# The turn of a group's row maxima, placed behind the tenth step's scores and products with V, and its split at the end of that step

## The chip, the cores and the metric

One core of one Trainium2 chip runs the whole program. The metric is the device time of one execution in microseconds; the figure for a kernel is the median of its runs. TensorE (PE) multiplies matrices, VectorE (DVE) reduces and combines, ScalarE (ACT) takes exponentials and copies, GpSimd (POOL) does elementwise work and indirect transfers, and SyncE (SP) issues most of the transfers (DMAs). Each engine works through its own list of instructions in order; semaphores tie them together.

## The reference, cut to what matters

The input x is 4 sequences of 1024 tokens with 256 numbers each. The program computes

```python
x = x + 0.5 * ffn(layernorm(x))          # 8 experts, top 2, capacity 512
x = x + attention(layernorm(x))
x = x + 0.5 * ffn(layernorm(x))
# attention, 16 heads of 16, RoPE on q and k:
scores = einsum('bhqd,bhkd->bhqk', q, k) / sqrt(16)
scores = scores + causal                 # -1e9 above the diagonal
attn = softmax(scores, axis=-1)
out = einsum('bhqk,bhkd->bhqd', attn, v)
out = out.transpose(0, 2, 1, 3).reshape(B, S, 256) @ wo + bo
```

The change is in the attention. The softmax subtracts each row's maximum before it takes the exponential.

## The kernel before, in words

The first expert stage takes roughly the first third of the time, the attention follows (about 620 to 1305 us of the span), the second expert stage is last.

**Groups and steps.** The attention works on one sequence (batch `b`) after the other, and in each on four groups `g` of four heads (`GH = 4`). A group has `NP_ = 12` steps, one for each pair of a half `c` of the queries (512 columns) and a tile `j` of 128 keys that the causal mask leaves; a batch has 48 steps. Inside a group, a step's number `p` runs from 0 to 11, so that the tenth step is `p == 9`. The tenth steps of a batch are its steps 9, 21, 33 and 45, counted from zero; the last one is the 46th. The loop over the batches is preceded by a part that prepares batch 0 (the first group's maxima are turned there, outside of the changed functions), and followed by one that finishes the last.

**A step on each engine.** For each of four heads PE computes a score tile (`score_pe`, L998, with the mask at L1001), ACT takes its exponential out of one of two banks into `PR` (`exp_act`, L1011), and after the second head's score PE computes the four heads' products of the *previous* step with V (`value_pe`, L1026). A score waits for its bank, so for the exponential two scores ahead.

**The maxima.** The scores are computed with the negative row maxima already inside: each group's `STQ` has three extra rows (`STACK:ROWS`), which hold the maximum split into three bf16 parts. So the maxima of a group have to be known before its first score. They are computed one group ahead, between the scores: `max_pe` (L936, the mask at L940) computes a unit of scores into one of three banks, and `max_dve` (L951) reduces it into `MX`. The units begin in steps 10 and 11 of the group before the previous one (`MAX_FIRST = -2`) and end in step 8 (`MAX_LAST = 8`). Step 9 has none. At the end of step 8, `max_join_dve` (L958) joins the two halves. In step 9, `max_turn_pe` (L971) transposes `MX` into bank 7, and `max_split_dve` (L980, L982, L984, L986, L988) splits it into the three parts `M3`. Then SP (`maxrow_sync`) writes `M3` to DRAM (`max_rows`, L871), waits for it, and reads it back in another order into the rows of `STQ` (L873). The next group's first score waits for that:

```python
if p == 0 and h == 0:
    pe.wait_ge(at["m_row"], 16 * (4 * b + g + 1))
```

**The stacks.** `STQ` and `STK` hold the parts of q and k of one group, in two buffers. `next_stack_sync` loads each in two halves of 12 transfers (L865): the first half after the eight first steps of the group that uses the buffer now, the second at the end of that group. On SP's queue the two transfers of the maxima stand between the two halves; stores of q and k parts of the next batch (`part_sync`, L847) stand among them in the second and third group. The first maximum unit of each half (L936) waits for its loads.

**Other work in the steps.** Each step may have a job of PE for the previous batch (output turns, the projection `proj`, the turns, logits and ranks of the next expert stage) or for the next batch (`turn_qkv`, the projections `qk` and `v`). `LAST_JOBS` and `NEXT_JOBS` give their steps: proj in steps 8 to 11, `qk` in steps 17, 19, ... 31, `v` in 18, 20, 22, 24, the turns of the expert stage in 33 to 36, the rank in 44. PE does a job at the end of its step; a job of PE waits until the previous one's bank is read. DVE does its part one step later, behind the first head's reductions: `v_dve` (L831) adds V's bias, `proj_dve` (L1074) adds a projection to `X`, `choice_dve` and `slot_dve` (L375 to L408) route the tokens. At the end of a step DVE has further work in `side_dve`, such as `low1_dve` (L812), and the outputs of a half (`out_dve`, L1056, L1059), in steps 3 and 7 of a group.

Of the kernel before, what the change touches and what calls it, by code (L numbers as in the profile page):

```python
# [64 lines left out]
MAX_FIRST, MAX_LAST = -2, 8  # L65
# [51 lines left out]
def build(nc, x, wq, bq, wk, bk, wv, bv, wo, bo, router_w, w1, w2, fbias, consts, rope, out):  # L117
    ctx = ExitStack()
    with ctx:
# [783 lines left out]
        def after(b, g, n):  # L903

            return (b, g + n) if g + n < NG else (b + 1, g + n - NG)
# [16 lines left out]
        def max_ends(b, step, pre, at_piece):  # L922

            g, p = divmod(step, NP_)
            return [after(b, g, 1)] if p == at_piece and (g + 1 < NG or pre) else []

        def max_pe(pe, b, g, n):
            heads, q, c, cols = MAXP[n]
            i = (4 * b + g) * MAX_N + n
            if n in (0, MAX_EARLY):  # L930
                pe.wait_ge(at[f"stk_in{g % 2}{int(n > 0)}"], (2 * b + g // 2 + 1) * STACKED)
            pe.wait_ge(at["mx_red"], i + 1)
            o = MAXB[n % 3][:, 0:len(heads) * cols].rearrange("p (h n) -> p h n", n=cols)
            diag = q // 4 == c
            for k, h in enumerate(heads):
                ins = nc.tensor.matmul(o[:, k, :], STQ[g % 2][0:STACK, h, q * P:q * P + P], STK[g % 2][0:STACK, h, c * C:c * C + cols],  # L936
                                       start=(k == 0), stop=not diag and k == len(heads) - 1, skip_group_check=True)
            if diag:
                mask = MASK16[:, :].unsqueeze(1).to_broadcast([P, len(heads), P])
                ins = nc.tensor.matmul(o[:, :, cols - P:cols], ID16[:, :], mask, start=False, stop=True, skip_group_check=True)  # L940
            ins.then_inc(at["mx_ps"], 1)
# [11 lines left out]
        def max_join_dve(dve, b, g):  # L953

            u = 4 * b + g
            dve.wait_ge(at["mx_red"], 3 + (u + 1) * MAX_N)
            a, c = (MX[:, i, 0:GH * TPB].rearrange("p (h q) -> p h q", h=GH)[:, :, 4:8] for i in range(2))
            nc.vector.tensor_tensor(a, a, c, ALU.max).then_inc(at["m_link"], 1)  # L958
# [9 lines left out]
        def max_turn_pe(pe, b, g):  # L968
            pe.wait_ge(at["m_link"], 4 * b + g + 1)
            pe.wait_ge(at["b7_free"], b7_use(b, g, "m") + 1)  # L970
            nc.tensor.transpose(B7[:, 0:P], MX[:, 0, :], ident).then_inc(at["m_done"], 1)  # L971
# [59 lines left out]
        def outputs(b, step, lag, prev):  # L1031

            g, p = divmod(step - lag, NP_)
            if g < 0:
                return [(b - 1, NG - 1, 1)] if p == NP_ - 1 and prev else []
            return [(b, g, 0)] if p == 3 and g < NG else [(b, g, 1)] if p == NP_ - 1 and g < NG else []
# [133 lines left out]
        def groups_pe(pe, b, prev, pre):  # L1170
            before = None
            for step in range(STEPS):
                pieces = max_pieces(b, step, pre)
                for h in range(GH):
                    score_pe(pe, b, step, h)
                    if h == 0:
                        for u in max_ends(b, step, pre, MAX_LAST + 1):
                            max_turn_pe(pe, *u)
                    if h == 1:
                        if step:  # L1180
                            value_pe(pe, b, step - 1)
                        elif prev:
                            value_pe(pe, b - 1, STEPS - 1)
                    for piece in of_head(pieces, h):
                        max_pe(pe, *piece)
                for u in outputs(b, step, PE_LAG, prev):
                    out_pe(pe, *u)
                for job in jobs(b, step, prev, pre):
                    job_pe(pe, *job, before)
                    before = job  # L1190
            if before is not None:
                pe.wait_ge(*released(*before))
# [12 lines left out]

        def groups_dve(dve, b, prev, pre):
            for step in range(STEPS):
                for u in max_ends(b, step, pre, MAX_LAST + 1):
                    max_split_dve(dve, *u)
                pieces = max_pieces(b, step, pre)  # L1210
                for h in range(GH):
                    for piece in of_head(pieces, h):
                        max_dve(dve, *piece)
                    if h == 0:
                        for job in jobs(b, step - 1, prev, pre):
                            job_dve(dve, *job)
                    if h == 1 and step == 0:
                        v_copy_dve(dve, b, prev)
                for u in max_ends(b, step, pre, MAX_LAST):
                    max_join_dve(dve, *u)  # L1220
                for u in outputs(b, step, DVE_LAG, prev):
                    out_dve(dve, *u)
                side_dve(dve, b, step, prev, pre)
# [333 lines left out]
```

## Time and profile before

| What | us |
|---|---|
| median of 3 runs | 1780.99 (1773.23 to 1782.94) |
| the profiled execution, its own time | 1773.86 |
| its span, first to last instruction | 1772.1 |
| PE busy / DVE busy / ACT busy / POOL busy | 1513.9 / 1104.0 / 786.1 / 722.4 |
| mean granted TensorE clock | 0.929 of full speed |

All times of the profile are counted from the start of the span. Busy time of an engine is the time in which one of its instructions ran, waiting not counted; PEld is PE's loading of weights, which overlaps its matmuls. A wait is named by the instruction that waited and the instruction that released it.

### The profile page before, as it was taken

The numbers are of one execution on the slowest core, as the hardware profiler recorded it, in microseconds if no ns is written. First come the engines' busy times: TensorE is split into PE (matmuls) and PEld (weight loads), VectorE is DVE, ScalarE is ACT, GpSimd is POOL, SyncE is SP. The second block draws the span as 40 slices with busy tenths as digits, with TensorE's granted clock in tenths as the row PEclk, the third lists the DMA queues.
The fourth block names the chain that finished last, engine by engine and source line by source line (L and its number), as shares of the span: only waits on it lengthen the run. The fifth ranks groups of instructions, "written<-read, shape, count | busy, mean of one in ns | idle before, by whom it ended". The sixth has DMA issues, their size and how long they took to land. (4 is left out here: it accounts for less than half of the span.)

```text
span 1772.1 us, 29482 instructions
## 1 busy us (share of the span) xinstructions
PE 1513.9 (85%) x10048; PEld 1089.5 (61%) x10048; DVE 1104.0 (62%) x2542; ACT 786.1 (44%) x1693; POOL 722.4 (41%) x629
## 2 busy tenths in 40 slices
PE   3528999999983789999989998999963999999996
PEld 3427888888972334435544553453433988888895
DVE  5653444555534868878988798878544555455552
ACT  1122444444422155665666555666632344444441
POOL 2673455555525303500450335031034455555563
PEclk9759999999996689999999999999985999999998
DMA  9337333443214401221122302131013434433441
GB/s 332 124 104 228 91 89 94 95 95 71 45 22 142 125 21 38 90 68 44 36 75 66 117 28 83 56 116 49 26 48 107 108 95 95 95 89 89 95 95 63
DMA packets 129690, 157.18 MB, mean 89 GB/s; under 512 B 15419, under 2 KB 118405, under 8 KB 129488
## 3 DMA queue, kind: packets, MB, share of 16 engines
q1 hardware_dynamic: 104016, 121.70, 21.8%
q0 software_dynamic: 24192, 33.69, 9.9%
q8 instruction: 51, 0.84, 0.2%
q10 hardware_dynamic: 1392, 0.63, 0.2%
q14 instruction: 39, 0.32, 0.1%
HBM read 92.45 MB, written 68.85 MB: 91 GB/s over the span
## 5 line engine op out<-in xcount | busy, mean ns | idle before, releaser
L1011 ACT ACTIVATE PR<-bank 128x512 f32<-128x512 f32 (+3 forms) x768 | 349.9, 491 | 211.5 <-PE bank L1001 156.4
L951 DVE TENSOR_REDUCE MX<-bank 128x1 f32<-128x512 f32 (+3 forms) x608 | 365.6, 654 | 75.1 <-PE bank L940 45.4
L668 POOL DMA_INDIRECT token_sum<-YS,GOAL x120 | 202.2, 1685 | 315.5 <-ACT YS L557 265.8
L582 DVE CAST HH<-GE 128x512 fp32r<-128x512 f32 x256 | 116.3, 454 | 341.2 <-ACT GE L539 338.4
L499 PE MATMUL bank<-W2H,HH 128*128 128x256 f32 x1024 | 292.0, 285 | 20.2 <-DVE HL L584 20.2
L539 ACT ACTIVATE GE<-bank 128x512 f32<-128x512 f32 x256 | 152.3, 600 | 340.6 <-PE bank L486 319.9
L499 PE MATMUL bank<-W2L,HH 128*128 128x256 f32 x1024 | 291.1, 284 | 0.0
L499 PE MATMUL bank<-W2H,HL 128*128 128x256 f32 x1024 | 290.0, 283 | 0.0
L998 PE MATMUL bank<-STQ,STK 99*128 99x512 bf16 (+3 forms) x768 | 247.8, 334 | 17.9 <-ACT PR L1011 13.7
L936 PE MATMUL bank<-STK,STQ 96*128 96x512 bf16 (+3 forms) x768 | 237.1, 346 | 19.5 <-DVE MX L951 14.4
L499 PEld LDWEIGHTS bank<-W2H,HH 128*128 128x128 f32 x1024 | 194.3, 190 | 34.6 <-issue 18.4
L499 PEld LDWEIGHTS bank<-W2H,HL 128*128 128x128 f32 x1024 | 194.0, 189 | 7.4
L417 POOL DMA_INDIRECT expert_rows<-XN,SLT x112 | 117.1, 1045 | 193.0 <-DVE XN L408 153.5
L499 PEld LDWEIGHTS bank<-W2L,HH 128*128 128x128 f32 x1024 | 194.0, 189 | 0.0
L584 DVE TENSOR_TENSOR HL<-GE,HH 128x512 fp32r<-128x512 f32 x256 | 187.8, 734 | 8.8
L936 PEld LDWEIGHTS bank<-STK,STQ 96*128 96x128 bf16 x768 | 68.5, 100 | 173.1 <-DVE MX L951 100.0
L486 PE MATMUL bank<-XEH,W1H 128*128 128x512 f32 x512 | 166.5, 407 | 3.4 <-DVE XEL L471 3.4
L1026 PE MATMUL bank<-PR,V 128*32 128x512 f32 (+3 forms) x1536 | 167.0, 507 | 0.5 <-ACT PR L1011 0.5
L486 PE MATMUL bank<-XEL,W1H 128*128 128x512 f32 x512 | 163.0, 399 | 0.0
L486 PE MATMUL bank<-XEH,W1L 128*128 128x512 f32 x512 | 161.3, 396 | 0.0
L998 PEld LDWEIGHTS bank<-STQ,STK 99*128 99x128 bf16 x768 | 76.2, 100 | 110.1 <-ACT PR L1011 69.7
L606 POOL TENSOR_TENSOR W2L<-WRAW,W2H 128x256 fp32r<-128x256 f32 x112 | 105.6, 942 | 44.4 <-ACT W2H L519 44.1
(144 smaller groups left out, 2325.3 us busy)
## 6 DMA issues: line engine op xcount, KB each, us to landing
WRAW<-in_L_ffn_w_dram SPq DMA_DIRECT2D x32, 1024.0 KB, 9.1
XR<-expert_rows SPq DMA_DIRECT2D x32, 518.0 KB, 4.5
qk_parts<-PT SPq DMA_DIRECT2D x32, 384.0 KB, 2.6
STQ<-qk_parts SPq DMA_DIRECT2D x192, 64.0 KB, 2.3
STK<-qk_parts SPq DMA_DIRECT2D x192, 64.0 KB, 2.3
expert_rows<-ZERO SPq DMA_DIRECT2D x16, 518.0 KB, 11.9
token_sum<-X SPq DMA_DIRECT2D x8, 1024.0 KB, 10.4
X<-in_L_attn_x_dram SPq DMA_DIRECT2D x4, 1024.0 KB, 16.3
```

The lines of the kernel that those rows point to most:

```text
L417: nc.gpsimd.indirect_dma_start(out=xe[:, :], out_offset=bass.IndirectOffsetOnAxis(ap=slt[:, c * TPB + t:c * TPB + t + 1], axis=0), in_=xn[ ...
L486: ins = nc.tensor.matmul(UP[f % 4][:, :], w[:, d, cols], a[k][:, d, :], start=(i == 0), stop=(i == len(ops) - 1))
L499: ins = nc.tensor.matmul(o, h[:, f % 4, rows], w[:, f, :], start=(f == 0 and t % 2 == 0 and i == 0), stop=(f == NF - 1 and i == 2), skip_g ...
L539: nc.scalar.activation(GE[:, f % 2, :], UP[f % 4][:, :], ACT.Gelu_apprx_tanh).then_inc(s["gelu"], 1)
L582: nc.vector.tensor_copy(HH[:, f % 4, :], GE[:, f % 2, :]).then_inc(s["h_hi"], 1)
L584: nc.vector.tensor_tensor(HL[:, f % 4, :], GE[:, f % 2, :], HH[:, f % 4, :].bitcast(F32), ALU.subtract).then_inc(s["h_lo"], 1)
L668: nc.gpsimd.indirect_dma_start(out=acc[ph][:, :], out_offset=bass.IndirectOffsetOnAxis(ap=GOAL[:, k, t:t + 1], axis=0), in_=YS[k][:, t, :] ...
L936: ins = nc.tensor.matmul(o[:, k, :], STQ[g % 2][0:STACK, h, q * P:q * P + P], STK[g % 2][0:STACK, h, c * C:c * C + cols], start=(k == 0), ...
L951: nc.vector.tensor_reduce(rows, o, AX.X, ALU.max).then_inc(at["mx_red"], 1)
L998: ins = nc.tensor.matmul(STB[n % 2][:, 0:cols], STK[g % 2][0:ROWS, h, j * P:j * P + P], STQ[g % 2][0:ROWS, h, q0:q0 + cols], start=True, s ...
L1011: nc.scalar.activation(PR[:, n % (2 * GH), 0:cols], STB[n % 2][:, 0:cols], ACT.Exp, scale=SCORE_SCALE).then_inc(at["exp"], 1)
L1026: ins = nc.tensor.matmul(PVB[32 * h:32 * h + 32, off:C], V[:, j, (g * GH + h) * VW:(g * GH + h) * VW + 32], PR[:, (step * GH + h) % (2 * G ...
```

## The change

On PE, the turn of the maxima leaves the place behind the first head's score of the tenth step and goes behind all four scores, the maximum units and the products with V, ahead of the step's output turn and jobs. On DVE, the split leaves the start of the step and goes behind the step's jobs and the join, ahead of the outputs and the side work. The turn and the split themselves, and SP's queue, stay as they are.

```diff
--- before.py
+++ after.py
@@ -1173,9 +1173,6 @@
                 pieces = max_pieces(b, step, pre)
                 for h in range(GH):
                     score_pe(pe, b, step, h)
-                    if h == 0:
-                        for u in max_ends(b, step, pre, MAX_LAST + 1):
-                            max_turn_pe(pe, *u)
                     if h == 1:
                         if step:
                             value_pe(pe, b, step - 1)
@@ -1183,6 +1180,8 @@
                             value_pe(pe, b - 1, STEPS - 1)
                     for piece in of_head(pieces, h):
                         max_pe(pe, *piece)
+                for u in max_ends(b, step, pre, MAX_LAST + 1):
+                    max_turn_pe(pe, *u)
                 for u in outputs(b, step, PE_LAG, prev):
                     out_pe(pe, *u)
                 for job in jobs(b, step, prev, pre):
@@ -1205,8 +1204,6 @@
 
         def groups_dve(dve, b, prev, pre):
             for step in range(STEPS):
-                for u in max_ends(b, step, pre, MAX_LAST + 1):
-                    max_split_dve(dve, *u)
                 pieces = max_pieces(b, step, pre)
                 for h in range(GH):
                     for piece in of_head(pieces, h):
@@ -1218,6 +1215,8 @@
                         v_copy_dve(dve, b, prev)
                 for u in max_ends(b, step, pre, MAX_LAST):
                     max_join_dve(dve, *u)
+                for u in max_ends(b, step, pre, MAX_LAST + 1):
+                    max_split_dve(dve, *u)
                 for u in outputs(b, step, DVE_LAG, prev):
                     out_dve(dve, *u)
                 side_dve(dve, b, step, prev, pre)
```

## Rows read from the trace of the kernel before

**Rows 1.** The page: span; part 1, busy us (share) xinstructions.
```profile
span 1772.1 us, 29482 instructions
...
PE 1513.9 (85%) x10048; PEld 1089.5 (61%) x10048; DVE 1104.0 (62%) x2542; ACT 786.1 (44%) x1693; POOL 722.4 (41%) x629
```

**Rows 2.** Busy time by stretches, attention stage, sum over four stretches.
```profile
sum 685.00, PE 630.53 PEld 311.76 DVE 536.17 ACT 417.99 POOL 178.06; mean PE 157.63 PEld 77.94 DVE 134.04 ACT 104.50 POOL 44.51
```

**Rows 3.** Waits from 620 to 1310 us: us in total, times, longest.
```profile
PE bank L971 <- DVE MX L958: 11.0, 12, 1.8
...
DVE M L980 <- PE bank L971: 8.0, 16, 0.8
```

**Rows 4.** Timeline, batch 0, steps 9 to 12: start us, us, engine, instruction.
```profile
655.48 0.34 PE L998 MATMUL bank<-STQ,STK 99*128 99x384 bf16 x1
...
656.48 0.17 DVE L958 TENSOR_TENSOR MX<-MX 128x16 f32<-128x16 f32 x1
...
656.71 0.33 PE L971 MATMUL bank<-KC,MX 128*128 128x128 f32 x1 [0.83 <-DVE MX L958]
...
656.87 0.33 PE L998 MATMUL bank<-STQ,STK 99*128 99x384 bf16 x1
...
657.07 0.28 DVE L980 TENSOR_SCALAR M<-bank 32x128 bf16<-32x128 f32 x1 [0.42 <-PE bank L971]
...
658.26 0.21 DVE L988 CAST M<-MR 32x128 bf16<-32x128 f32 x1
...
658.65 0.43 SPq L871 DMA_DIRECT2D max_rows<-M  x1
...
660.54 0.25 SPq L873 DMA_DIRECT2D STQ<-max_rows  x1
...
660.60 0.40 PE L936 MATMUL bank<-STK,STQ 96*128 96x128 bf16 x4
...
664.00 0.38 PE L998 MATMUL bank<-STQ,STK 99*128 99x512 bf16 x1
```

**Rows 5.** Timeline, start of the loop.
```profile
622.93 0.32 SPq L873 DMA_DIRECT2D STQ<-max_rows  x1
...
625.19 0.61 PE L998 MATMUL bank<-STQ,STK 99*128 99x512 bf16 x1 [1.91 <-DMA STQ<-max_rows]
```

**Rows 6.** Timeline, third groups' tenth steps and on, batches 0 and 1.
```profile
752.55 0.27 SPq L873 DMA_DIRECT2D STQ<-max_rows  x1
...
756.05 0.38 PE L998 MATMUL bank<-STQ,STK 99*128 99x512 bf16 x1
...
921.40 0.48 ACT L1011 ACTIVATE PR<-bank 128x384 f32<-128x384 f32 x1
...
922.20 0.33 PE L971 MATMUL bank<-KC,MX 128*128 128x128 f32 x1 [1.84 <-DVE MX L958]
...
923.91 0.33 PE L998 MATMUL bank<-STQ,STK 99*128 99x384 bf16 x1
...
926.03 0.27 SPq L873 DMA_DIRECT2D STQ<-max_rows  x1
...
930.45 0.38 PE L998 MATMUL bank<-STQ,STK 99*128 99x512 bf16 x1
```

**Rows 7.** Timeline, jobs of PE in tenth steps, batches 0 and 1.
```profile
701.56 0.33 PE L971 MATMUL bank<-KC,MX 128*128 128x128 f32 x1 [0.23 <-DVE MX L958]
...
703.36 0.30 SPq L871 DMA_DIRECT2D max_rows<-M  x1
...
704.05 0.73 PE L756 MATMUL bank<-XTH,WH 128*128 128x512 f32 x2 [0.39 <-DVE VN L831]
...
704.81 0.25 SPq L873 DMA_DIRECT2D STQ<-max_rows  x1
...
825.18 0.51 PE L756 MATMUL bank<-WH,XTH 128*128 128x256 f32 x2 [0.33 <-DVE X L1074]
```

**Rows 8.** Timeline, batch 1, 46th step and the start of batch 2.
```profile
963.65 0.17 DVE L958 TENSOR_TENSOR MX<-MX 128x16 f32<-128x16 f32 x1
...
965.58 0.27 DVE L375 COPY TOT<-bank 128x128 f32<-128x128 f32 x1
...
969.76 0.25 DVE L408 SCALAR_TENSOR_TENSOR XN<-EW,RS 128x8 f32<-128x8 f32 x2
...
970.96 1.11 POOL L417 DMA_INDIRECT expert_rows<-XN,SLT  x1 [35.35 <-DVE XN L408]
...
971.20 0.78 SPq L865 DMA_DIRECT2D STQ<-qk_parts  x2
...
971.49 0.38 PE L998 MATMUL bank<-STQ,STK 99*128 99x512 bf16 x1
...
973.93 2.78 SPq L865 DMA_DIRECT2D STK<-qk_parts  x6
...
979.48 0.39 PE L936 MATMUL bank<-STK,STQ 96*128 96x512 bf16 x1 [0.45 <-DMA STK<-qk_parts]
```

## Prediction, made before the changed kernel was run

> **What bounds the kernel now.** I read the page's head first [rows 1]. Its own execution took 1773.86 us beside a span of 1772.1 us; the median of the three plain runs shown is 1780.99 us, so I make the sum against 1773.86 and carry the difference over to the median. TensorE (PE) is busy 1513.9 us, VectorE (DVE) 1104.0 us. Then the table by stretches, for the attention stage alone [rows 2]: of the 685 us from 620 to 1305 us PE is busy 630.5 and DVE 536.2. So PE sets the pace, and the whole stage holds only 54.5 us in which it stands still. The two expert stages around it are not touched.
>
> Then the list of waits of the same stretch [rows 3]. PE waits 11.0 us, in 12 places, for the join (L958) before it may turn the row maxima (L971). DVE waits 8.0 us in 16 places for that turn. Of the 16 turns one lies ahead of the loop and is unchanged; 15 are moved, three of them without a wait. 11.0 us is all that the wait in front of the turn can give, 0.62% of the time.
>
> Last the timeline, site by site. A typical place is the one at 656.7 us [rows 4]. PE has the first score of the tenth step at 655.48, would be free at about 655.88, and stands still 0.83 us because the turn is next in its order and DVE joins only at 656.48 to 656.65. Then come the turn, the second score at 656.87, the products with V, the third and the fourth score. ScalarE (ACT) runs out of scores at the same moment. DVE splits from 657.07 to 658.47 and SP sends two transfers of maxima, at 658.65 and 660.54; the next group's first score, at 664.00, needs the second to have landed.
>
> **How much later the maxima may come.** The only place where PE really waited for them is the start of the loop [rows 5]: issue 622.93, score 625.19, so 2.26 us from the second issue to the score; I call it 2.3. Between the second issue and the next group's first score lie 3.46 us at 656.7 us [rows 4], so the spare time there is 1.2 us. The three other bare places and the two at the end of a batch have 3.5 to 4.0 us. At the three in a batch's third group it is 3.5, 4.4 and 4.4 us ([rows 6] has the first two). The other six have full jobs of PE in between and over 7 us; lateness costs them nothing.
>
> **The change, part by part.** No instruction is removed or added: 15 turns, 15 times five DVE instructions and 15 pairs of transfers, all as before. What moves is the order.
>
> (a) The turn behind the scores. At 656.7 us [rows 4] the second score could go at about 656.0 instead of 656.87 and all behind it 0.85 us sooner: third score 657.3, fourth 657.55, turn 657.8. The split begins 0.36 us after a turn begins (656.71 to 657.07), so at 658.15: 1.08 us later than before. So there the maxima come 1.1 us later while PE wants them 0.85 us sooner, against 1.2 us of spare time. The next score comes earlier only by the smaller of 0.85 and 1.2 - 1.1, so by 0.1 us. The first product of step eleven (L936 at 660.60) needs the stack whose loads SP issues until the first transfer of maxima at 658.65, and if these land 1.9 us behind, it stays where it is as well. For the four bare places (three as this one, one with 4.0 us and 0.65 us of gain, another held at 0.3): 0.1 + 0.1 + 0.3 + 0.65 = 1.2 us.
>
> (b) Three places with a wait of 1.84 us (748.7, 922.2, 1103.2), where DVE is late by one step's side work [rows 6]. The second score can go at once; the third and fourth then hang on ACT, which has its first exponential done at 921.88. The fourth comes at 922.4 instead of 923.91, the turn at 922.65 instead of 922.20 (again 0.36 us ahead of the split); PE is 1.35 us ahead after it and the split 0.45 us late. With 4.4 us of distance (926.03 to 930.45) the spare time is 2.1 and the whole 1.35 stays, twice; at 748.7 the spare 1.2 - 0.57 leaves 0.63 us, and I count 0.9, because a later wait for the stack there shrinks. Sum 3.6 us.
>
> (c) Jobs of PE and DVE in the same step. At three places (701.6, 870.1, 1049.3) DVE adds V's bias behind the split and PE waits 0.39 us for it, at three (822.8, 1002.0, 1182.5) it adds a projection behind the split and PE waits 0.33 [rows 7]. Now that DVE work comes ahead of the split, so these waits go; with 0.23 us in front of the turn at the first three (701.56) and some 0.1 us of order I count 0.75 and 0.4 us each: 2.25 + 1.2 = 3.45 us.
>
> (d) Step 46 of the batches 1 and 2 (963.9 and 1144.8 us) [rows 8]. Here DVE's job of the tenth step is slot_dve, which runs from 965.58 to 970.01, 4.43 us, behind the split. Now the split stands behind it. Join done 963.82, slot_dve 963.85 to 968.28, split until 969.7 instead of 965.65: 4 us later. First transfer 969.75, second 1.6 to 1.9 behind it, 971.5, landed for PE at 973.8; the score stands at 971.49. So 2.3 us are lost there, and with some crowding by GpSimd's scatters I count 2.4. Queued behind the late transfers on SP's queue is the second half of the next stack: 971.7 instead of 971.20, covered because PE is later still, and its old wait of 0.45 us at 979.48 goes. On DVE the reductions behind the pair begin at 969.9 as before. GpSimd gets its routing 1.7 us earlier, for nothing. Cost: 2 x 2.4 - 0.45 = 4.35 us.
>
> If nothing covered the moved jobs, (c) would give nothing, and if the maxima were never late, (a), (b) and (d) would give all of the 11.0. The bounds of the one price that the trace shows only once, issue to score: from below 1.5 us, the least distance between the two issues of a pair (703.36 to 704.81 in [rows 7]; up to 2.2 us among the 16), from above 3.2 us, last stack issue of 976.28 to the product at 979.48 [rows 8], which ran beside other transfers. I take 2.3, the same transfer itself.
>
> The Trainium skill, "DMA: Bandwidth & Descriptors", section "Anatomy of one DMA", gives about 2.0 us of fixed cost for one transfer. Two of them by that page are 4.0 us; the rows have 1.89 + 2.26 = 4.15, so by the page (d) would cost 0.3 us less in all. Its "Rules for kernel authors" advise issuing a transfer early and waiting late; this change issues later, so that rule speaks for the second rival below; the 1.2 us of spare time [rows 4, 5] bear it out in part.
>
> Sum: 1.2 + 3.6 + 3.45 - 4.35 = 3.9 us less, 0.22%. 1773.86 - 3.9 = 1770.0 for the profiled execution, 1780.99 - 3.9 = 1777.1 for the median.
>
> **The rivals.** What tells from no change here is about 0.5%, 9 us: the three runs alone spread 9.7 us.
>
> *All the waits go.* The maxima land in 1.5 us after the issue, the stack is no limit, so (a) gives 4 x 0.83, (b) 3 x 1.5, (c) its 3.45, and (d) costs 2 x 1.6 less 0.45: 8.5 us, 1772.5. For it: the first transfers of the pairs land as early as 1.45 us after their issue. Against: the one clean row says 2.3. To pass 9 us, (d) would have to cost nothing too. Chance 0.14.
>
> *The maxima become the bound.* The row-max chain is late at every short distance, because transfers land 3.2 us after their issue: (a) -0.8 three times and -0.25, (b) -0.3 at one place and 1.35 twice, (d) 2 x 3.3: -2.65 + 2.4 + 3.45 - 6.6 = -3.4, so 1784.4, slower than before. For it: at step 46 GpSimd's scatters start at 970.96 [rows 8], just where the transfers now go. Against: the other places are quiet. It decides from about 2.8 us of landing on. Chance 0.18.
>
> *Nothing moves.* What PE gains in front of the turn it waits again at the next exponential or reduction, and (d) is covered by a part of the same: 1781. Against it: at that moment ACT has no score left to work on [rows 4], so it is no limit. Chance 0.14.
>
> Forecast 0.54; its own range 1774 to 1780.
>
> **How the numbers follow.** Forecast 1777.1. All three rivals lie within 8 us of it, and the runs before spread from 1773 to 1783, so the range is 1769.5 to 1785. Faster by over 0.5%: the first rival with luck, 0.09. Slower by over 0.5%: the second with a worse (d), 0.04. Within: 0.87.
>
> **What would show it.** No wait of L971 for L958 (11.0 us gone) and DVE's 8.0 us for the turn smaller. The split some 1.1 us later against its group's steps, and 4 us later in step 46. The first score of batches 2 and 3 (L998) waiting 2 to 2.5 us for max_rows. The waits of L756 for VN and X (0.39, 0.33) gone. PE's standstill in the stage about 50 us instead of 54.5. The prediction is wrong if L998 waits for max_rows in all short places for over 1 us, or not even in step 46, or if PE's waits for reductions (L936) grow by what L971 lost.

## The result and the profile after

The changed kernel took 1767.97 us (median of 4 runs, 1766.14 to 1772.03), the kernel before, in the same comparison, 1779.27 us (4 runs, 1773.23 to 1782.94). The ratio is 0.9942, with an interval of 0.9913 to 0.9970: faster by some 10 us. The forecast was 1777.1 us, the range 1769.5 to 1785, and faster by over 0.5% had a chance of 0.09. With more runs the difference became smaller (0.9967 and 0.9960 in two comparisons of 12 runs, below). Three executions in the series below (6121, 3982 and 1848 us) stood far above all others of their kernel and are left out of the medians. The profiled execution took 1772.03 us, 1.8 us less than that of before.

The page's head of the changed kernel, which answers to [rows 1]. The busy times over the whole span have stayed.

```profile
span 1770.3 us, 29482 instructions
...
PE 1514.2 (86%) x10048; PEld 1089.3 (62%) x10048; DVE 1104.1 (62%) x2542; ACT 785.8 (44%) x1693; POOL 723.1 (41%) x629
```

Its table by stretches for the attention stage, as in [rows 2]. PE stands still 685.00 - 634.19 = 50.8 us instead of 54.5.

```profile
sum 685.00, PE 634.19 PEld 313.73 DVE 535.73 ACT 419.36 POOL 181.22; mean PE 634.19 PEld 313.73 DVE 535.73 ACT 419.36 POOL 181.22
```

Its waits from 620 to 1310 us, to be read against [rows 3]: the 11.0 us in front of the turn (L971) are gone. Instead DVE waits 15.6 us for the turn where it waited 8.0, PE waits 14.4 us for reductions (L936, 11.7 before) and at five places for the next group's maxima (4.8 and 2.5; one of the five is the start of the loop, as before, with 2.0 us).

```profile
DVE M L980 <- PE bank L971: 15.6, 13, 1.5
...
PE bank L936 <- DVE MX L951: 14.4, 23, 2.2
...
PE bank L756 <- DVE VN L831: 5.5, 4, 2.5
PE bank L998 <- DMA STQ<-max_rows: 4.8, 4, 2.2
PE bank L936 <- DMA STK<-qk_parts: 3.1, 5, 0.9
PE bank L998 <- issue: 2.5, 1, 2.5
```

The timeline of the first tenth step, which answers to [rows 4] (the stage begins 2.17 us earlier here).

```profile
653.07 0.17 DVE L958 TENSOR_TENSOR MX<-MX 128x16 f32<-128x16 f32 x1
...
654.18 0.33 PE L998 MATMUL bank<-STQ,STK 99*128 99x384 bf16 x1
...
654.40 0.28 PE L971 MATMUL bank<-KC,MX 128*128 128x128 f32 x1
...
654.72 0.28 DVE L980 TENSOR_SCALAR M<-bank 32x128 bf16<-32x128 f32 x1 [1.48 <-PE bank L971]
...
656.76 0.40 PE L936 MATMUL bank<-STK,STQ 96*128 96x128 bf16 x4 [0.33 <-DMA STK<-qk_parts]
...
657.61 0.25 SPq L873 DMA_DIRECT2D STQ<-max_rows  x1
...
660.16 0.38 PE L998 MATMUL bank<-STQ,STK 99*128 99x512 bf16 x1
```

The turn stands behind the fourth score and DVE waits 1.48 us for it. From the second transfer of maxima (657.61) to the next group's first score (660.16) there are 2.55 us; there were 3.46.

**A measure by group.** Each of the fifteen groups of the loop whose tenth step has a turn is measured from the first score of its ninth step to the first score of the next group: "the last four steps". The first eight steps are not changed by the edit, but they are not all equal. Six groups (the second ones, batch 0's third and batch 1's first) take the same to 0.05 us in all 18 profiles. Others wait for a stack for a while (batch 0, fourth: 24.7 to 24.9 us before, 24.3 to 24.5 after). And in the third and fourth groups of batches 1 and 2 the granted clock falls in most profiles, whatever the kernel: batch 1's third group takes 34.0 us where it stays full and up to 38.8 where it falls. Here (batch, group) and us:

```
term       group   before   after   forecast   measured
(b)        0,2     12.95    11.57   -0.9       -1.38
           1,2     13.83    12.08   -1.35      -1.75
           2,2     13.82    12.08   -1.35      -1.74
(c) 10th   1,0     16.14    15.55   -0.4       -0.59
           2,0     16.15    15.54   -0.4       -0.61
           3,0     16.14    15.54   -0.4       -0.60
(c) 22nd   0,1     16.58    15.48   -0.75      -1.10
           1,1     16.66    17.31   -0.75      +0.65
           2,1     16.66    17.31   -0.75      +0.65
(a)        0,0     11.86    11.43    }         -0.43
           0,3     11.86    11.95    } -1.2    +0.09
           3,1     11.86    12.26    } in all  +0.40
           3,2     11.32    11.14    }         -0.18
(d)        1,3     12.17    14.37   +2.4       +2.20
           2,3     12.17    14.10   +2.4       +1.93
sum                210.17   207.71             -2.46
```

### The profile page after: what moved, and what is told of

Its sections match the earlier page's. It is cut to its first block and busy times, and to the rows that moved or that the text cites. A ratio compares the mean times of both kernels' runs of the same rounds, so it can differ in the third digit from the quotient of the medians.

```text
span 1770.3 us, 29482 instructions
## 1 busy us (share of the span) xinstructions
PE 1514.2 (86%) x10048; PEld 1089.3 (62%) x10048; DVE 1104.1 (62%) x2542; ACT 785.8 (44%) x1693; POOL 723.1 (41%) x629
## 5 line engine op out<-in xcount | busy, mean ns | idle before, releaser
L936 PE MATMUL bank<-STK,STQ 96*128 96x512 bf16 (+3 forms) x768 | 237.0, 346 | 22.9 <-DVE MX L951 17.5
L936 PEld LDWEIGHTS bank<-STK,STQ 96*128 96x128 bf16 x768 | 68.4, 99 | 177.8 <-DVE MX L951 104.2
```

## The experiments

Each was compared with the kernel before on the same chip. The sums that the expectations name run in part over sixteen groups, with an unchanged one of 8.04 us; the sums told beside them are of fifteen. A group is named by batch and number, so that (1,1) is the second group of batch 1.

### The changed kernel once more

No edit.

> The changed kernel once more, unchanged, beside the kernel before. Theory S (schedule): what the reordering gives is what the last four steps of the 15 groups show in the two profiles, 2.2 us in the sum and some 1 us of shorter stack waits behind them, about 3 us; the rest of the measured 10 us is TensorE's granted clock, which falls at other moments in each execution. Then the ratio lies nearer to 1 than 0.9942, about 0.998. Theory R (real and elsewhere): the change brings 10 us that the one pair of profiles hides; then the ratio comes out at 0.994 again.

1771.51 us (12 runs, 1763.55 to 1775.68) against 1775.91 (35 runs of before, 1768.43 to 1786.10): 0.9967, 0.9946 to 0.9988. The gain is 5.9 us by the ratio (4.4 by the medians), not 10, and the kernel before is at 1776 here, not at the 1781 of its three first runs. The ratio lies between those of the two theories, nearer to S. The profile repeats the table: 17.33 in group (1,1), 14.68 and 13.93 in the two of (d); (2,1) has 17.95, with a stretch at the lower clock.

### The turn moved, the split left at the start of the step

```diff
--- after.py
+++ pe_only.py
         def groups_dve(dve, b, prev, pre):
             for step in range(STEPS):
+                for u in max_ends(b, step, pre, MAX_LAST + 1):
+                    max_split_dve(dve, *u)
...
-                for u in max_ends(b, step, pre, MAX_LAST + 1):
-                    max_split_dve(dve, *u)
                 for u in outputs(b, step, DVE_LAG, prev):
```

> The turn on PE behind the scores and products as in the changed kernel, the split on DVE at the start of the tenth step as before. Theory S: PE is freed at the turn (11 us of wait gone), but DVE stands in front of the split for a turn that comes about 1 us later, with V's bias and the projection's addition queued behind it, so the waits of PE for these (0.39 and 0.33 us at three places each) grow by about 1 us each: 6 us lost against the changed kernel there; in the 46th step of batches 1 and 2 the split is ahead of slot_dve and comes 1 us late instead of 4, 4 us won against the changed kernel. In all 1 to 3 us slower than the changed kernel. A rival (only the turn matters): equal to the changed kernel less the 4 us of the 46th steps, so faster than it by 4 us.

1783.19 us (12 runs), ratio 1.0035, 1.0009 to 1.0060: slower than before by 0.35%, and 11.7 us slower than the changed kernel, where 1 to 3 us were expected. The sum of the fifteen groups is 221.1 us, against 208.6 in the changed kernel's profile beside it. The timeline of batch 1's tenth step shows the mechanism.

```profile
823.63 0.18 DVE L958 TENSOR_TENSOR MX<-MX 128x16 f32<-128x16 f32 x1
...
826.31 0.28 DVE L980 TENSOR_SCALAR M<-bank 32x128 bf16<-32x128 f32 x1 [2.51 <-PE bank L971]
...
827.64 0.67 DVE L1074 TENSOR_TENSOR X<-bank,X 128x512 f32<-128x512 f32 x1
...
828.37 0.50 PE L756 MATMUL bank<-WH,XTH 128*128 128x256 f32 x2 [2.10 <-DVE X L1074]
```

DVE has joined at 823.81 and stands 2.51 us before the split; the addition of the projection is behind it, so PE's next projection waits 2.10 us instead of 0.33. The group takes 19.41 us instead of 16.14, more than the wait alone, because the granted clock falls in it: the same product (L756, 128x256) takes 0.63 us for two where it takes 0.40 elsewhere. In batches 2 and 3, where the clock stays full, the same place takes 17.90: 1.76 us more than before, which is just the longer wait (2.10 - 0.33). So a late turn makes DVE wait, and DVE's wait comes back at PE through the job behind it.

### The split moved, the turn left in its place

```diff
--- after.py
+++ dve_only.py
                     score_pe(pe, b, step, h)
+                    if h == 0:
+                        for u in max_ends(b, step, pre, MAX_LAST + 1):
+                            max_turn_pe(pe, *u)
...
-                for u in max_ends(b, step, pre, MAX_LAST + 1):
-                    max_turn_pe(pe, *u)
                 for u in outputs(b, step, PE_LAG, prev):
```

> The split on DVE at the end of the step as in the changed kernel, the turn on PE behind the first score as before. Theory S: PE's 11.0 us of wait for the join stay; the waits of 0.39 and 0.33 us for DVE's jobs go (2.2 us); the 46th steps of batches 1 and 2 still send their maxima 4 us late, against a score that comes no sooner, so 2.3 us are lost there each. In all 2 to 3 us slower than before. Rival (the gain is DVE's order): faster than before by 3 us or more.

1776.99 us (12 runs), 1.0002, 0.9982 to 1.0022: the same, where 2 to 3 us more were expected; the sum of the fifteen groups is 213.5 us, 3.3 above the first profile of before, 2.3 of them in (0,2), where the clock fell. By group it isolates (c): the tenth steps go to 15.60, the 22nd to 16.00, 16.17 and 16.17. With the late turn added, (1,1) and (2,1) are at 17.31. So the late split gives 0.5 us there and the late turn takes 1.14. The late split alone also gives the whole loss of (d): 14.60 and 13.97.

### The 46th step of batches 1 and 2 in the old order

```diff
--- after.py
+++ old46.py
+                    if h == 0:
+                        for u in max_ends(b, step, pre, MAX_LAST + 1) if prev and step == 45 else []:
+                            max_turn_pe(pe, *u)
...
-                for u in max_ends(b, step, pre, MAX_LAST + 1):
+                for u in max_ends(b, step, pre, MAX_LAST + 1) if not (prev and step == 45) else []:
                     max_turn_pe(pe, *u)
```

and the split likewise.

> The changed kernel with turn and split of the 46th step of batches 1 and 2 in their old places. Theory S: the last four steps of these two groups take 12.17 us again instead of 14.37 and 14.10, so 4.1 us less than the changed kernel, and no wait of 2 us for max_rows is left; all other groups as in the changed kernel. Rival (something else than slot_dve makes these groups long, such as the stack's transfers or the clock): they stay at 14 us.

1765.57 us (12 runs), 0.9942, 0.9918 to 0.9967, 5.9 us below the changed kernel on the same chip. The groups are back at 12.18 and 12.19, as expected: 4.1 us of the 5.9 are the steps' own. Some of the rest lies behind them, in the first groups of batches 2 and 3 (see the clock, below).

### The 46th step: turn late, split ahead of the slots

```diff
--- after.py
+++ split46_first.py
+                for u in max_ends(b, step, pre, MAX_LAST + 1) if prev and step == 45 else []:
+                    max_split_dve(dve, *u)
                 pieces = max_pieces(b, step, pre)
...
-                for u in max_ends(b, step, pre, MAX_LAST + 1):
+                for u in max_ends(b, step, pre, MAX_LAST + 1) if not (prev and step == 45) else []:
                     max_split_dve(dve, *u)
```

> The changed kernel, but in the 46th step of batches 1 and 2 the split stands ahead of slot_dve again (the turn stays behind the scores). Theory S (slot_dve in front of the split is the cost): the maxima come about 1 us later than before instead of 4, the spare time there is 1.4 us, so the last four steps of these groups take 11.9 to 12.3 us instead of 14.37 and 14.10, as good as with everything in its old place (12.18 and 12.19). Rival (already the late turn costs the group): 13 us or more, as with the turn alone moved, where they take 13.24.

1766.54 us (5 runs), 0.9940, 0.9920 to 0.9960. Both groups take 13.24 us: better than 14.4 and 14.1, worse than the old order's 12.18. So the expectation (11.9 to 12.3) failed and its rival, that the late turn alone already costs the group, held. Its timeline there:

```profile
954.25 0.21 DVE L988 CAST M<-MR 32x128 bf16<-32x128 f32 x1
...
958.59 0.25 DVE L408 SCALAR_TENSOR_TENSOR XN<-EW,RS 128x8 f32<-128x8 f32 x2
958.75 2.35 DVE L951 TENSOR_REDUCE MX<-bank 128x4 f32<-128x512 f32 x4
...
959.49 0.34 PE L936 MATMUL bank<-STK,STQ 96*128 96x384 bf16 x1 [1.84 <-DVE MX L951]
```

The maxima are in time now (4.36 us from the second transfer to the score). But the split could not begin before the late turn, `slot_dve` is behind it, and the first reduction of step 47 begins at 958.75: PE waits 1.84 us for a bank. In this step DVE has no time to give, and whatever starts later on it comes out at PE.

### The 22nd steps: the split behind the side work

```diff
--- after.py
+++ split22_late.py
-                for u in max_ends(b, step, pre, MAX_LAST + 1):
+                for u in max_ends(b, step, pre, MAX_LAST + 1) if not (prev and step == 21) else []:
                     max_split_dve(dve, *u)
                 for u in outputs(b, step, DVE_LAG, prev):
                     out_dve(dve, *u)
                 side_dve(dve, b, step, prev, pre)
+                for u in max_ends(b, step, pre, MAX_LAST + 1) if prev and step == 21 else []:
+                    max_split_dve(dve, *u)
```

> The changed kernel, but in the 22nd step of batches 1 to 3 the split goes behind the side work (eight statistics, eight aggregations, one subtraction on DVE). Theory S (DVE stands 1.07 us in front of the split, and with the statistics behind it becomes the last of that step, so PE waits for its reductions): the last four steps of the second groups of batches 1 and 2 fall from 17.31 to 16.1 us or less, under the 16.66 of before, and of batch 3 from 12.26 to 11.9 or less. Rival (the PE order makes these 0.65 us): they stay at 17.3.

1764.99 us (6 runs), 0.9938, 0.9920 to 0.9956. First the changed kernel's 22nd step of batch 1:

```profile
864.20 0.28 PE L971 MATMUL bank<-KC,MX 128*128 128x128 f32 x1
...
864.51 0.28 DVE L980 TENSOR_SCALAR M<-bank 32x128 bf16<-32x128 f32 x1 [1.07 <-PE bank L971]
...
865.84 2.69 DVE L271 BATCH_NORM_STATS2 BST<-X 128x6 f32<-128x256 f32 x8
...
871.20 1.28 DVE L951 TENSOR_REDUCE MX<-bank 128x4 f32<-128x512 f32 x2
...
871.94 0.34 PE L936 MATMUL bank<-STK,STQ 96*128 96x384 bf16 x1 [0.87 <-DVE MX L951]
```

then the same place with the split behind the side work:

```profile
861.99 2.69 DVE L271 BATCH_NORM_STATS2 BST<-X 128x6 f32<-128x256 f32 x8
...
862.82 0.28 PE L971 MATMUL bank<-KC,MX 128*128 128x128 f32 x1
...
865.97 0.27 DVE L980 TENSOR_SCALAR M<-bank 32x128 bf16<-32x128 f32 x1
...
868.72 1.28 DVE L951 TENSOR_REDUCE MX<-bank 128x4 f32<-128x512 f32 x2
```

In the changed kernel DVE stands 1.07 us for the turn with the whole side work behind it (eight statistics of 2.69 us together, their aggregation, `low1_dve`), and the next step's reductions come so late that PE waits 0.87 us. With the side work ahead of the split DVE does not stand, and the groups take 16.20 us each instead of 17.31. In (3,1), where 11.9 or less was expected, the same edit costs: 12.94 instead of 12.26, because no job of PE follows there and the next group's first score waits 1.80 us for the maxima.

### Both steps mended

```diff
--- after.py
+++ mix.py
+                    if h == 0:
+                        for u in max_ends(b, step, pre, MAX_LAST + 1) if prev and step in (21, 45) else []:
+                            max_turn_pe(pe, *u)
...
-                for u in max_ends(b, step, pre, MAX_LAST + 1):
+                for u in max_ends(b, step, pre, MAX_LAST + 1) if not (prev and step in (21, 45)) else []:
                     max_turn_pe(pe, *u)
```

and on DVE the split at the start of the step where `prev and step == 45`, else at its end.

> The changed kernel with the 46th steps of batches 1 and 2 in their old order, and in the 22nd steps of batches 1 to 3 the turn in its old place and the split at the end. Each group's last four steps then should take what they took in the run that had this order: 16.17, 16.17 and 11.86 for the second groups, 12.18 and 12.19 for the fourth, the others as in the changed kernel. The sum over the 16 groups is 209.1 us, against 218.2 before and 215.8 in the changed kernel. If the groups hang together (rival: a gain of one is given back in the next), the sum stays at 212 or more.

1762.62 us (6 runs, 1760.18 to 1767.76), 0.9927, 0.9907 to 0.9946: the lowest median of all, 14.1 us below the kernel before (1776.68, 11 runs). By the ratios it can't be told from the other kernels near it (0.9929 to 0.9943), whose intervals overlap its own; by the groups it is the best, with 200.56 us for the fifteen against 203.8 to 205.8. (3,1) is back at 11.86, (1,1) at 16.16. Less the sixteenth group, 201.1 us were expected.

### The kernel before, the first transfer of maxima sent twice

```diff
--- before.py
+++ before_pair.py
-            sp.dma_start(md.rearrange("a p n -> p a n"), M3[:, :, :]).then_inc(at["m_out"], 16)
-            sp.wait_ge(at["m_out"], 16 * u + 16)
+            for n in range(2):
+                sp.dma_start(md.rearrange("a p n -> p a n"), M3[:, :, :]).then_inc(at["m_out"], 16)
+                sp.wait_ge(at["m_out"], 32 * u + 16 * n + 16)
```

> The kernel before, with the first transfer of each pair of the maxima sent twice, the second after the first has landed: the maxima come 1.5 to 1.9 us later everywhere, and nothing else changes. It measures the spare time. With a landing 2.3 us behind the issue the spare time is 1.2 us in the bare groups (first and third of batch 0, third of batch 3), so these grow by 0.3 to 0.7 us, the fourth groups (1.3 and 1.4 us) by 0.1 to 0.5, and the groups with 2.1 us or more by nothing. With a landing of 1.5 us nothing grows; with one of 3.2 us the bare groups grow by 1.2 us or more and the third groups of batches 1 and 2 by 0.3 to 0.7.

One run, 1778.15 us. The maxima come 1.1 to 1.6 us later. The four bare groups grew by 0.00, 0.52, 0.00 and 0.13 us: the spare time there is 1.1 us or a little more, as forecast from [rows 4, 5] (1.2). (0,2) grew from 12.95 to 15.24, which lateness can't explain: from its second transfer to the score behind it there are 4.29 us, and PE does not wait there. This opened the question of the clock.

### Is it the 34th step?

The kernel before with the new order in the 34th steps alone (the third groups, term b):

```diff
--- before.py
+++ only34.py
-                        for u in max_ends(b, step, pre, MAX_LAST + 1):
+                        for u in max_ends(b, step, pre, MAX_LAST + 1) if step != 33 else []:
                             max_turn_pe(pe, *u)
...
+                for u in max_ends(b, step, pre, MAX_LAST + 1) if step == 33 else []:
+                    max_turn_pe(pe, *u)
```

and the split likewise.

> The kernel before with the new order in the 34th step of each batch alone (third groups of batches 0, 1, 2, and 3), where PE waited 1.84 us three times. Expected in the last four steps of these groups: 11.6, 12.1, 12.1 and 11.1 us instead of 12.95, 13.83, 13.82 and 11.32, 5 us in all; all other groups as before, so 213.2 us in the sum, and faster than the changed kernel, which has 215.8. Rival (a gain in one group is taken back in the next): the fourth groups grow.

1764.60 us (7 runs, 1759.44 to 1770.99), 0.9929, 0.9898 to 0.9961, sum 205.3 us, as expected (213.2 less 8.04); the fourth groups did not grow by more than 0.1 us. Four steps of fifteen, three of them with the long wait, give all that the whole change gives, and more: on the same chip the changed kernel has 1771.35. The others together cost: (c) -1.6, (a) without (3,2) +0.1, (d) +4.1 by the table.

And the other way round, the mended kernel with the old order in the 34th steps, twice:

```diff
--- mix.py
+++ mix_old34.py
-                        for u in max_ends(b, step, pre, MAX_LAST + 1) if prev and step in (21, 45) else []:
+                        for u in max_ends(b, step, pre, MAX_LAST + 1) if prev and step in (21, 45) or step == 33 else []:
                             max_turn_pe(pe, *u)
```

and its counterpart at the end of the step, and the split, likewise.

> The mixed kernel with the old order in the 34th step of every batch. Last four steps of the third groups at full clock 12.95, 13.83, 13.82 and 11.32 us again instead of 11.72, 12.08, 12.08 and 11.01: 4.7 us more than the mixed kernel. Theory C (clock): in batch 0 the clock falls there again, so that group takes 14 us or more. Theory S (schedule alone): 12.95 us at full clock.

> The same kernel a second time, for a second profile. Theory C: the clock falls in batch 0's third group in at least one of the two. Theory S: in neither.

1770.08 us (10 runs), 0.9943, 0.9922 to 0.9965; the second, one run, 1770.24. Sums 210.13 and 209.23 us, where the mended kernel has 200.56. Of these 9 us 5.0 are the schedule's (the expectation's own four numbers add up to that, not to 4.7), and 3.5 are the clock in (0,2) and in (1,2) or (2,2). The ratios show less: 0.9943 beside 0.9927 is 2.8 us, with intervals that overlap. The two kernels were measured on different chips, so the medians, 7.5 us apart, don't settle it.

### More profiles of both kernels

No edits: the kernel before four times, the changed kernel a third time.

> The kernel before against itself: the control. Its ratio shows what a comparison of this kind gives for no change (expected 0.998 to 1.002), and its profile whether the first one, at 1773.86 us, was a fast execution of this kernel. Theory S: groups cost the same as in the first profile wherever TensorE keeps its full clock; differences lie only where it fell.

> One more profile of the kernel before. Theory C: in the third group of batch 0, behind the wait of 1.84 us, TensorE's clock falls in some executions of this order (it fell in two of three profiles that have it, each time at a price of 2.3 us), and in none that has the new order there.

> A further profile of the kernel before. Theory C: 14 us or more in the last four steps of batch 0's third group, with a lowered clock. Theory S: 12.95 us.

> As the one before it: 14 us or more under theory C, 12.95 us under theory S.

> The changed kernel a third time. Theory S (about 4 us of schedule, the rest of the first 10 us chance): ratio 0.997 to 0.999. Theory C (schedule and, with fewer long waits of TensorE, fewer stretches at its lower clock): 0.994 to 0.997.

The kernel before against itself: 1776.30 us (12 runs), 0.9995, 0.9977 to 1.0014, so twelve runs tell 0.2%. Its medians in the comparisons of all these sections are 1775.9 us (35 runs), 1776.7 (11), 1775.8 (23) and, on a fourth chip, 1780.0 (12). The changed kernel: 1771.35 us (12 runs, 1767.52 to 1775.17), 0.9960, 0.9943 to 0.9977. The single runs of before took 1777.62, 1773.73 and 1773.41 us.

What they are for is the granted clock in the last four steps of (0,2). Tables by stretches (stretch, us, busy time of PE, PEld, DVE, ACT and POOL, granted clock, DMA share, GB/s) for the first profile of before, a second of before, the mended kernel with the old 34th steps, and the changed kernel:

```profile
742.00:757.00 15.00, 12.76 (x106) 5.56 (x104) 11.31 (x25) 9.64 (x23) 5.31 (x4) 1.00 0.36 109
```

```profile
740.00:756.00 16.00, 13.89 (x105) 5.56 (x103) 11.00 (x24) 9.39 (x23) 5.30 (x4) 0.89 0.34 102
```

```profile
738.00:755.00 17.00, 15.01 (x106) 6.49 (x105) 11.07 (x24) 9.70 (x23) 5.32 (x4) 0.80 0.34 104
```

```profile
737.00:751.00 14.00, 13.43 (x109) 5.77 (x108) 12.04 (x25) 9.89 (x24) 5.33 (x4) 1.00 0.42 127
```

In the second profile of before the wait for the join is followed at once by slow products; from its timeline:

```profile
746.47 0.33 PE L971 MATMUL bank<-KC,MX 128*128 128x128 f32 x1 [1.87 <-DVE MX L958]
...
747.14 1.93 PE L1026 MATMUL bank<-PR,V 128*32 128x512 f32 x8
```

The eight products with V take 1.93 us; in the tenth step of another group, at full clock, the same eight take 1.07. Counted over all profiles: with the turn of the 34th step in its old place the clock falls from 2.4 to 1.2 GHz for a moment in (0,2) in 8 of 9 profiles (14.1 to 14.3 us in four of before, 15.1 to 15.3 in the four of other kernels with the turn there, instead of 12.95). With the new order, 0 of 9. In (1,2) and (2,2) it falls in 4 of 18 places with the old order (15.1 to 15.3 instead of 13.83) and in 0 of 18 with the new. The single profile on which the prediction rests was the one of nine without the fall.

The same shows on the other side, at the waits that (d) made. From the second profile of the changed kernel, the start of batch 2:

```profile
969.38 0.46 PE L998 MATMUL bank<-STQ,STK 99*128 99x512 bf16 x1 [2.85 <-issue]
...
969.74 0.63 PE L998 MATMUL bank<-STQ,STK 99*128 99x512 bf16 x1
```

Such a score takes 0.38 us at full clock ([rows 8]). In the five profiles with the late split in the 46th step (the changed kernel three times, the split moved alone, the split behind the side work) the first scores of batches 2 and 3 wait 2.0 to 2.9 us, and in 7 of these 10 places the clock falls right there; the first eight steps then take 0.7 to 1.8 us more than their 24.9 at full clock without a wait for a stack. In the other 13 profiles, without that wait, it does so in 0 of 26.

## Why the prediction was wrong

**The steps that failed.** The time came out below the range because of the last step of the working, where the sum was put on the median of three runs: "1780.99 - 3.9 = 1777.1 for the median". And within the sum of 3.9 us three terms were mis-stated: (c) at the 22nd steps, forecast as a gain of 0.75 us each, cost 0.65 at two of three places; (a) gave 0.1 us instead of 1.2; and the granted clock, which falls behind waits of this length, was in no term. The errors of (c) and (a) go against the miss, so they don't explain it.

*The base.* On three chips the median of the kernel before is 1775.8 to 1776.7 us, 5 us below that of the three runs; with 1776 in its place the same sum gives 1772.1, and the changed kernel measures 1771.5 and 1771.4 on two of them. On the fourth chip the kernel before has 1780.0 us in 12 runs, near the base that was taken. On which chip the first three runs were made is not on record, so whether they were high by chance or by their chip stays open. The first comparison shows a gain of 10.3 us by its ratio, the two of twelve runs 5.9 and 7.1, both on the side of a larger gain than 3.9; so 3 to 4 us of the miss of 9.1 did not come again with more runs and are chance. The text had named the spread of 9.7 us and yet taken the median as given.

*The clock, which no term counted.* The price of the 34th step of batch 0 was read as a wait of 1.84 us. In 8 of 9 profiles this wait is followed by a stretch at 1.2 GHz, which costs 1.1 to 2.3 us more, and in 4 of 18 the waits in batches 1 and 2 likewise (1.3 to 1.5 us). Over the profiles of the kernel before alone the fifteen groups take 211.9 us on average (five) and 208.1 after (three): 3.8 us, where the first profile shows 2.5. The rows read ahead ([rows 6]) could not tell of it, since they come from the one profile without the fall. The change takes these falls away and brings new ones behind the waits of (d). Over the whole loop the clock stood at its lower level for 33 to 51 us in the five profiles of before and for 41 to 48 in the three of the changed kernel, so a gain in clock is shown at the 34th steps alone, not for the whole.

The Trainium skill, "TensorE: Matmul & The Clock Gate", section "HAM oscillation — how this bites in real kernels", tells of a kernel whose waits for data, of about 3 to 5 us, throttle the array again in every pass. The waits here are shorter, 1.84 us, and the lower clock followed them all the same, in eight of nine executions at one place.

The section "Anatomy of one DMA" that the prediction draws on gives its 2.0 us for transfers that GpSimd issues. These are issued by SP, and the runs decide: 1.45 to 2.2 us from the first to the second of a pair, and 2.1 to 3.0 from the second to a score that waits.

**Point by point.**

(b) was right in kind and too small: 4.9 us instead of 3.6 in the first profile, and 6.4 by the means of five and three profiles, with the clock. The second score goes at once, and ACT's exponentials, not the maxima, set the rest.

(c), tenth steps: right in kind, 1.8 us instead of 1.2.

(c), 22nd steps: failed at two of three places. Forecast 0.75 us less, measured 0.65 more. That V's bias comes ahead of the split was right, and is worth 0.5 (the split moved alone). What was left out is what the late turn does to DVE: 1.07 us idle with the statistics behind it. The prediction asked who waits for the maxima, not what is queued behind the split; it had named the sign itself ("if PE's waits for reductions (L936) grow by what L971 lost"), and they grew by 2.7 us, a quarter of the 11.0: 0.87 and 0.88 in the two groups and 0.85 in (3,1). It had also forecast DVE's wait for the turn to shrink from 8.0 us; it is 15.6.

(a) 1.2 us forecast, 0.1 measured in the first profile; (3,1) went the wrong way (+0.40 instead of a gain of up to 0.65), by the same cause: with the turn in its old place it is at 11.86.

(d) was right in its mechanism: the first scores of batches 2 and 3 wait 2.53 and 2.16 us for the maxima, where 2 to 2.5 were forecast. The 46th step of batch 1:

```profile
958.45 0.17 DVE L958 TENSOR_TENSOR MX<-MX 128x16 f32<-128x16 f32 x1
...
962.90 0.27 DVE L980 TENSOR_SCALAR M<-bank 32x128 bf16<-32x128 f32 x1
...
965.79 0.25 SPq L873 DMA_DIRECT2D STQ<-max_rows  x1
...
968.48 0.58 PE L998 MATMUL bank<-STQ,STK 99*128 99x512 bf16 x1 [2.53 <-issue]
```

From the join to the second transfer there are 7.34 us, where the forecast had 7.85 (963.65 to 971.5), and to the score 10.03 (forecast 10.15). The second transfer follows the first by 1.46 us instead of 1.6 to 1.9, and from it to the score there are 2.69 instead of 2.3; the two errors nearly cancel. The cost in the last four steps is 2.20 and 1.93 us for 2.4 and 2.4. The old wait of 0.45 us for the stack is gone, as forecast, but the clock behind the new wait takes more: the first eight steps of (2,0) take 26.2 us on average after and 25.3 before.

So by the groups (b) gave 1.3 us more than forecast, (c) and (a) together 2.9 less (1.7 of 4.65), and (d) cost 4.1 us in the last four steps instead of 4.8. That makes 2.5 us in the first profile and 3.8 by the means of the profiles. The first eight steps are the same in sum by these means, 457.6 and 457.5 us, though single profiles lie between 451 and 462. From the first to the last score of the loop five profiles of before have 678.8 us on average and three of after 674.8: 3.9 less. The two comparisons of twelve runs say 5.9 and 7.1 us less, with intervals that reach down to 2.1 and 4.1. That these 3.9 us are the forecast's is luck: the clock and (b) made up for (c) and (a). What the medians have beyond that stays open; the new order in the 34th steps alone also gained more by its ratio (12.6 us) than its groups show (211.9 - 205.3 = 6.6, and 9.0 from the first to the last score).

**The rivals.** *The maxima become the bound* did not come: at the short places PE waits 0.2 to 0.4 us for them, and the price from issue to score is 2.1 to 2.4 us wherever PE waited (2.14 at 749.73), below its 2.8. Only at the start of batch 2 it is higher, 2.69 at 968.48 and 2.7 to 3.0 in the five profiles with the late split; GpSimd's scatters run there, but also at the start of batch 3, where it is 2.3 to 2.4, so why it is higher stays open. *All the waits go* did not come either: its time, 1772.5, is near that of the longer series, but 6.8 us of its 8.5 hang on (a) and (c) in full, which gave 1.7. *Nothing moves* is refuted by (b) and by the new order in the 34th steps alone.

## What to carry to other kernels

When a producer is moved later, list what stands behind its consumer on the consumer's own queue: a late turn cost nothing where DVE had nothing to do, 1.1 us where the statistics stood behind the split, and 1.8 us where a job that PE waits for did (3.3 with the clock's fall). Decide such an order step by step, not for all steps alike: the same move gave 1.4 to 1.8 us in three steps, took 0.65 in two and 2 in two more, and the mix of both orders had the lowest median and the shortest groups. Before pricing a wait of TensorE, look at the granted clock right behind it in more than one profile, and take no base for a forecast from three runs that spread 10 us.

## What the runs showed of the hardware

TensorE's clock fell from 2.4 to 1.2 GHz after a single wait of 1.84 to 1.87 us within otherwise busy steps: eight products that take 1.07 us took 1.93, and the group lost 1.1 to 2.3 us, about as much again as the wait. The same code in the same place did or did not show it from one execution to the next (8 of 9, 4 of 18), and where the new order had taken the wait away it was not seen (0 of 27). Behind waits of 2.0 to 2.9 us at the start of batches 2 and 3 it fell in 7 of 10 places, and without them in 0 of 26.

A transfer of the maxima from SP's queue took 2.1 to 2.4 us from its issue to the first product that waits for it, around the one row of before (2.26, [rows 5]), and 2.7 to 3.0 at the start of batch 2.

The part of the execution outside the loop varies by itself: in 18 profiles the attention's first score stands at 620.5 to 626.4 us, and what follows the last takes 469.6 to 473.6. Together that can be 10 us, as wide as the whole effect. Inside the loop the clock adds its part: batch 1's third group takes 34.0 to 38.8 us for the same first eight steps.
